# Own buffers and earlier loads for the last two chunks of a two-layer transformer's final projection

**Profile.** How to read it: one execution, slowest core, us unless ns; L and a number is a source line. 1 busy time by engine, 2 the same in 40 slices (tenths; PEclk the granted TensorE clock), 3 DMA queues, 4 the chain that set the end, 5 groups by cost and what they waited for, 6 DMA issues and landing times.

```text
span 2059.0 us, 27353 instructions
## 1 busy us (share of the span) xinstructions
PE 1960.8 (95%) x10480; PEld 847.7 (41%) x10480; DVE 1316.9 (64%) x1709; ACT 977.4 (47%) x1913; POOL 434.6 (21%) x688
## 2 busy tenths in 40 slices
PE   6999999999999999999999899999999999999995
PEld 4444434333333333333333344444345555555432
DVE  4774645668999999999991223232448888888611
ACT  1010101027887888788886312111017777777730
POOL 2101111011121211112122302000003444444520
PEclk9999999989999999999999899999989999999998
DMA  6656673362233442345401344242253666657324
GB/s 218 162 149 159 168 183 98 113 154 48 48 52 50 73 67 49 51 79 93 80 12 68 98 140 127 88 148 77 102 96 59 96 96 97 93 103 130 89 67 153
DMA packets 152050, 207.55 MB, mean 101 GB/s; under 512 B 25712, under 2 KB 96368, under 8 KB 149872
## 3 DMA queue, kind: packets, MB, share of 16 engines
q1 hardware_dynamic: 120736, 145.16, 32.2%
q0 software_dynamic: 29696, 60.35, 11.9%
q10 hardware_dynamic: 1488, 0.29, 0.1%
HBM read 131.25 MB, written 73.40 MB: 99 GB/s over the span
## 4 chain that ended last, share of the span: by engine, by line
PE 83%; DVE 6%; DMA 5%; issue 2%; ACT 2%; POOL 1%; ACTq 0%; SPq 0%; DVEq 0%; POOLq 0%
PE pair L1282 25%; PE bank L1613 18%; PE pair L1546 17%; PE bank L1592 10%; PE bank L1282 9%; DVE mx L1198 5%; PE pair L1288 2%; DMA q_parts<-arena 1%; PE pair L1428 1%; PE bank L1297 1%; DMA bqk<-in_bqk 1%; ACT arena L904 1%; DMA bd4s<-in_bd 1%; DMA res<-arena 1%; DMA arena<-rden 1%
## 5 line engine op out<-in xcount | busy, mean ns | idle before, releaser
L1198 DVE TENSOR_REDUCE mx<-pair 128x2 f32<-128x1024 f32 (+2 forms) x840 | 894.5, 1104 | 134.0 <-PE pair L1546 67.8
L904 ACT ACTIVATE arena<-bank 128x512 f32<-128x512 f32 (+1 forms) x1084 | 563.3, 588 | 207.6 <-PE bank L1592 203.3
L904 ACT ACTIVATE prx<-bank 128x512 f32<-128x512 f32 (+1 forms) x539 | 285.3, 587 | 88.2 <-PE bank L1592 87.2
L1282 PE MATMUL pair<-arena,wqkv 128*128 128x512 f32 x512 | 249.6, 628 | 8.8 <-DVE arena L1129 6.7
L703 POOL DMA_DIRECT2D ctx<-cx x256 | 125.4, 496 | 584.3 <-ACT cx L794 582.9
L1592 PE MATMUL bank<-qst_first,kst_first 50*128 50x512 f32 (+2 forms) x628 | 231.5, 448 | 4.0 <-ACT prx L904 3.7
L1592 PE MATMUL bank<-qst_third,kst_third 50*128 50x512 f32 (+3 forms) x560 | 200.3, 437 | 2.9 <-ACT arena L904 2.2
L1592 PE MATMUL bank<-qst_second,kst_second 50*128 50x512 f32 (+3 forms) x560 | 201.8, 437 | 0.3
L1613 PE MATMUL bank<-arena 128*32 128x512 f32 (+3 forms) x1632 | 199.6, 569 | 1.7 <-POOL arena L696 1.2
L862 ACT ACTIVATE arena<-pair,bqk 128x512 fp32r<-128x512 f32 x64 | 43.9, 687 | 331.2 <-PE pair L1282 305.6
L1546 PE MATMUL pair<-kst_second,qst_second 48*128 48x512 f32 (+3 forms) x560 | 189.4, 444 | 7.8 <-DVE mx L1198 7.8
(11 more groups left out here) (154 smaller groups left out, 2082.0 us busy)
## 6 DMA issues: line engine op xcount, KB each, us to landing
q_parts<-arena SPq DMA_DIRECT2D x32, 512.0 KB, 3.3
k_parts<-arena SPq DMA_DIRECT2D x32, 512.0 KB, 2.8
v_ones<-arena SPq DMA_DIRECT2D x32, 512.0 KB, 3.3
arena<-v_ones SPq DMA_DIRECT2D x22, 512.0 KB, 10.4
qst_first<-q_parts SPq DMA_DIRECT2D x72, 128.0 KB, 4.1
kst_first<-k_parts SPq DMA_DIRECT2D x72, 128.0 KB, 7.0
wo<-code_halves POOLq DMA_DIRECT2D x8, 1024.0 KB, 6.2
prx<-code_halves POOLq DMA_DIRECT2D x8, 1024.0 KB, 5.8
```

The costliest lines, as they stand in the source:

```text
L904: act.activation(o, banks[ring_use(l, score_place(l, 4 * n + k))[0]][:, off:], ACT.Exp, scale=SCALE)\
L1198: ins = dve.reduce_max(mx[:, it % 2, half, 2 * side:2 * side + 2, qt:qt + 1], pair[n % 2][:, :, at:at + w], AX)
L1282: last = pe.matmul(o, a, b, start=start and n == 0, stop=stop and n == len(pairs) - 1)
```

**Timings so far.**

| what | us |
|---|---|
| measured time, median of 3 | 2059.18 |
| the profiled execution's own time, and its span | 2060.9, 2059.0 |
| TensorE busy in the whole span | 1960.8 (95%) |
| second pair of tiles of chunks 0 and 1 mixed (begin of the second addition) | 1978.95 |
| first half's contexts of the last step out of the bank (begin, length on ScalarE) | 1968.82, 0.60 |
| last weighing of values on TensorE ends | 2003.73 |
| second half's contexts of the last step out of the bank (begin, length) | 2003.80, 0.60 |
| matmuls of chunk 2 (begin, length) | 2023.52, 15.65 |
| matmuls of chunk 3 (begin, length) | 2041.72, 14.00 |

**Reference program.**

```python
x  = x + attn0(layernorm(x)) + ffn0(layernorm(x))
xn = layernorm(x)
scores = jnp.einsum('bhqd,bhkd->bhqk', q, k) / math.sqrt(hd)
scores = jnp.where(causal, scores, -jnp.inf)
att = jax.nn.softmax(scores, axis=-1)
out = jnp.einsum('bhqk,bhkd->bhqd', att, v)
out = out.transpose(0, 2, 1, 3).reshape(b, l, d)
attn1 = out @ Wo.T + bo
x  = x + attn1 + ffn1(xn)
```

**Patch.** Chunk 2 gets the place of the weights `wqkv`, which the attention uses as its second stage buffer, and chunk 3 that of the third stage buffer and `w4`; all three are free once the steps before the last have been weighed. SyncE loads the residual rows of both chunks as soon as those places are free, and, after the stores of the second pair of tiles, the contexts and reciprocals of chunk 2 and three of the four k slices of chunk 3. The last slice of chunk 3, and the last denominators with their reciprocals, are carried by SyncE with semaphores of their own; GpSimd no longer stores these denominators. GpSimd's denominators and reciprocals of the last two steps are moved ahead of the last masks, and VectorE's reciprocals come one tile earlier. The banks of chunks 2 and 3 are swapped. `place(l, i)` is the number of the chunk's buffers, and `unused` the wait until they are free.

```diff
-        def chunk_place(at):
-            fr = Layout(at)
+        def chunk_place(at, on=arena):
+            fr = Layout(at, on=on)
             return (fr.take(KT * CHUNK).rearrange("p (k t) -> p k t", k=KT),
                     fr.take(KT * CHUNK).rearrange("p (k t) -> p k t", k=KT),
                     fr.take(TT * DIM).rearrange("p (t d) -> p t d", t=TT))
 
-        cxn, rdr, xb = zip(chunk_place(EARLY), (*chunk_place(0)[:2], wo[:, 0]))
+        cxn, rdr, xb = zip(chunk_place(EARLY), (*chunk_place(0)[:2], wo[:, 0]), chunk_place(0, flat),
+                           (*chunk_place(STAGE)[:2], w4[:, :, :]))
...
-            return TT + i if i < 2 else t if i == 2 else TT + t
+            return TT + i if i < 2 else TT + t if i == 2 else t
...
         project_place = lambda l, i, t: 2 * t + i if l == 2 and i < 2 else TT * i + t
-        place = lambda l, i: i % 2 if l == 2 else 0
+        place = lambda l, i: i if l == 2 else 0
...
-        def context_loads(eng, l, i):
-
-            S, pl, a = F[l], l - 1, place(l, i)
-            b, c = i // NCH, i % NCH
-            if i > a:
-                eng.wait_ge(S["x1"], START + TT * (i if l < 2 else NCH))
-            src = ctxd[pl][b * DIM:(b + 1) * DIM, c * CHUNK:(c + 1) * CHUNK]
-            eng.wait_ge(A[pl][f"rden_out{c}"], DMA * QUADS * (b + 1))
-            eng.dma_start(cxn[a], src.rearrange("(k p) t -> p k t", p=P)).then_inc(chunk_sem(l, "ctx", i), DMA)
-
-        def reciprocal_loads(eng, l, i):
+        def unused(eng, l, i):
+
+            if l == 2 and i >= NCH:
+                eng.wait_ge(A[1]["pv_done"], START + len(GROUPS[1]) * (STEPS - NCH + i - 2))
+            elif l < 2 and i:
+                eng.wait_ge(F[l]["x1"], START + TT * i)
+
+        def context_loads(eng, l, i, ks=(0, KT)):
 
             pl, a = l - 1, place(l, i)
             b, c = i // NCH, i % NCH
-            eng.wait_ge(A[pl][f"rden_out{c}"], DMA * QUADS * (b + 1))
-            for k in range(KT):
+            unused(eng, l, i)
+            src = ctxd[pl][b * DIM + ks[0] * P:b * DIM + ks[1] * P, c * CHUNK:(c + 1) * CHUNK]
+            eng.wait_ge(A[pl][f"rden_out{c}"], DMA * (QUADS * b + QUADS * ks[1] // KT))
+            eng.dma_start(cxn[a][:, ks[0]:ks[1]], src.rearrange("(k p) t -> p k t", p=P)).then_inc(chunk_sem(l, "ctx", i), DMA)
+
+        def reciprocal_loads(eng, l, i, ks=(0, KT)):
+
+            pl, a = l - 1, place(l, i)
+            b, c = i // NCH, i % NCH
+            eng.wait_ge(A[pl][f"rden_out{c}"], DMA * (QUADS * b + QUADS * ks[1] // KT))
+            for k in range(*ks):
                 h = P // HD
                 src = rdend[pl][c, b * HEADS + k * h:b * HEADS + (k + 1) * h, :]
                 eng.dma_start(rdr[a][:, k], src.unsqueeze(1).to_broadcast([h, HD, CHUNK]))\
...
-            if l == 2 and i > 1:
-                eng.wait_ge(S[f"out{a}"], START + DMA * TT * (i // 2))
-            elif l < 2:
+            if l == 2:
+                unused(eng, l, i)
+            else:
...
-            def out_stores(i):
-                for t in range(TT):
-                    sp.wait_ge(S["x_ready"], START + (2 * t + i + 1 if i < 2 else TT * i + t + 1))
-                    sp.dma_start(out[i * CHUNK + t * P:i * CHUNK + (t + 1) * P, :], xb[place(2, i)][:, t])\
-                      .then_inc(S[f"out{place(2, i)}"], DMA)
-
-            for i in range(NCH):
-                out_stores(i)
+            def out_store(i, t):
+                sp.wait_ge(S["x_ready"], START + project_place(2, i, t) + 1)
+                sp.dma_start(out[i * CHUNK + t * P:i * CHUNK + (t + 1) * P, :], xb[place(2, i)][:, t])\
+                  .then_inc(S[f"out{i % 2}"], DMA)
+
             for i in range(NCH, CHUNKS):
                 row_loads(sp, 2, i)
+            for t in range(TT):
+                for i in range(NCH):
+                    out_store(i, t)
+                if t == 1:
+                    context_loads(sp, 2, 2)
+                    reciprocal_loads(sp, 2, 2)
+                    context_loads(sp, 2, 3, (0, KT - 1))
+                    reciprocal_loads(sp, 2, 3, (0, KT - 1))
+
+            it, qh = STEPS - 1, QHS - 1
+            heads = slice(it * QUAD, (it + 1) * QUAD)
+            dense = lambda d: d[qh, heads, :].rearrange("r (a t) -> (r a) t", t=DW)
+            sp.wait_ge(A[1]["cx"], START + 2 * STEPS)
+            sp.dma_start(dend[1][qh, heads, :], cx[HD:P:32, qh]).then_inc(S["tail_den"], DMA)
+            sp.wait_ge(S["tail_den"], START + DMA)
+            sp.dma_start(dni[:, qh], dense(dend[1])).then_inc(S["tail_dni"], DMA)
+            sp.wait_ge(A[1]["cx_out1"], DMA * (5 * it + QUAD))
+            k = KT - 1
+            src = ctxd[1][(BATCH - 1) * DIM + k * P:BATCH * DIM, qh * CHUNK:(qh + 1) * CHUNK]
+            sp.dma_start(cxn[3][:, k], src).then_inc(S["tail_ctx"], DMA)
+            sp.wait_ge(A[1]["rden1"], START + STEPS)
+            sp.dma_start(dense(rdend[1]), dno[:, qh]).then_inc(S["tail_rden"], DMA)
+            sp.wait_ge(A[1]["rden_out1"], DMA * it)
+            sp.wait_ge(S["tail_rden"], START + DMA)
+            h = P // HD
+            src = rdend[1][qh, BATCH * HEADS - h:BATCH * HEADS, :]
+            sp.dma_start(rdr[3][:, k], src.unsqueeze(1).to_broadcast([h, HD, CHUNK])).then_inc(S["tail_ctx"], DMA)
             for i in range(NCH, CHUNKS):
-                context_loads(sp, 2, i)
-                reciprocal_loads(sp, 2, i)
-            for i in range(NCH, CHUNKS):
-                out_stores(i)
+                for t in range(TT):
+                    out_store(i, t)
             for c in range(NCH):
...
+                    tail = l and it == STEPS - 1 and qh
...
-                    pool.dma_start(dend[l][qh, it * QUAD:(it + 1) * QUAD, :], cx[HD:P:32, qh])\
-                        .then_inc(S[f"cx_out{qh}"], DMA)
+                    if not tail:
+                        pool.dma_start(dend[l][qh, it * QUAD:(it + 1) * QUAD, :], cx[HD:P:32, qh])\
+                            .then_inc(S[f"cx_out{qh}"], DMA)
...
                 masks(last, diagonals[0])
+                denominators(last - 1, 0)
                 context_store(last - 1, 1)
-                denominators(last - 1, 0)
                 context_store(last, 0)
                 denominators(last - 1, 1)
-                masks(last, diagonals[1][:2])
                 denominators(last, 0)
-                masks(last, diagonals[1][2:])
                 reciprocal_store(last - 1, 1)
                 reciprocal_store(last, 0)
                 if l == 0:
                     context_loads(pool, 1, 1)
                     reciprocal_loads(pool, 1, 1)
+                masks(last, diagonals[1])
                 context_store(last, 1)
-                pool.wait_ge(S["cx_out1"], 5 * DMA * STEPS)
-                pool.dma_start(dni[:, 1], dense(dend[l], last, 1)).then_inc(S["den1"], DMA)
-                reciprocal_store(last, 1)
+                if l == 0:
+                    pool.wait_ge(S["cx_out1"], 5 * DMA * STEPS)
+                    pool.dma_start(dni[:, 1], dense(dend[l], last, 1)).then_inc(S["den1"], DMA)
+                    reciprocal_store(last, 1)
...
-                dve.wait_ge(chunk_sem(l, "ctx", i), DMA * (1 + KT) * (turn(l, i) + 1))
-                dve.tensor_tensor(cxn[a], cxn[a], rdr[a], ALU.mult).then_inc(S["ctx_n"], 1)
+                if ks[0]:
+                    dve.wait_ge(S["tail_ctx"], START + 2 * DMA)
+                else:
+                    dve.wait_ge(chunk_sem(l, "ctx", i), DMA * (1 + ks[1]) * (turn(l, i) + 1))
+                dve.tensor_tensor(cxn[a][:, ks[0]:ks[1]], cxn[a][:, ks[0]:ks[1]], rdr[a][:, ks[0]:ks[1]], ALU.mult)\
+                   .then_inc(S["ctx_n"], 1)
...
                 def reciprocals(it, qh):
-                    dve.wait_ge(S[f"den{qh}"], DMA * (it + 1))
+                    if l and it == STEPS - 1 and qh:
+                        dve.wait_ge(F[2]["tail_dni"], START + DMA)
+                    else:
+                        dve.wait_ge(S[f"den{qh}"], DMA * (it + 1))
...
+                    if t == 0:
+                        reciprocals(STEPS - 2, 0)
                     if t == 1:
-                        reciprocals(STEPS - 2, 0)
-                    if t == 2:
                         reciprocals(STEPS - 2, 1)
+                        if l:
+                            reciprocals(STEPS - 1, 0)
+                    if l and t == 2:
+                        context(2, 2, 2)
                 if l == 0:
                     opening(1)
-                for qh in range(QHS):
-                    reciprocals(STEPS - 1, qh)
-                    if l and qh == 0:
-                        context(2, 2, 0)
-                if l:
-                    for i in range(NCH, CHUNKS):
-                        mix(2, i, i % 2, tiles=range(TT - 1))
-                        if i + 1 < CHUNKS:
-                            context(2, i + 1, (i + 1) % 2)
-                        mix(2, i, i % 2, tiles=range(TT - 1, TT))
```

(24 more changed lines are left out.)

**After the run.** New time over old: 0.9916, so faster.

The changed kernel takes 2043.16 us, the median of 5 runs (2039.24 to 2059.13); the kernel before takes 2061.39 us, the median of 5 (2059.01 to 2067.39). The ratio is 0.9916, with a 95% interval of 0.9887 to 0.9945: faster, by less than was forecast, and 0.16 us above the upper end of the range. These are times of whole executions; in every run of either kernel the time is 1.7 to 1.9 us longer than its span (2043.16 us for a span of 2041.4).

A forecast was written before the change was run, and what follows sets the result against it. The prediction took TensorE, finishing batch 1's last projection, as the bound: 2003.75, plus twice 14.02 us of matmuls, 0.69 us for the last addition and 2.5 us to the end, is 2035.0; about 1 us of gap makes 2036, range 2033.5 to 2043.

The forecast's parts named there:

- the end of the program: After the last addition: 2.5 us from there to the end of the span, the closing term of the sum.
- the waits in the tail: TensorE after its last weighing: 19.79 us ahead of chunk 2's matmuls, then another wait for chunk 3; both nearly vanish.
- two times 14.02 us of matmuls: Projection of chunks 2 and 3 on TensorE after the last weighing: twice 14.02 us in the sum.
- The last denominators hidden behind chunk 2's matmuls: Chunk 3's last slice, denominators and reciprocals ready at 2016 to 2019, while chunk 2's matmuls last until 2017.8.
- a gap of 0 to 2 us: TensorE's wait between the matmuls of chunks 2 and 3, entered in the sum as about 1 us.
- The 2.81 us: Old tail: the time taken for the reciprocals to come back, used to expect 2 to 3 us per small transfer.
- TensorE goes on at 2003.75: End of the last attention step: chunk 2's loads land near 1995, so its matmuls start at 2003.75 without a wait.
- VectorE standing at the reciprocals or at chunk 2's product: Inside the last step: holds up mixing and tile releases, hands back all 23 us, 2064 us; slower had chance 0.02.

**Why the direction and the mechanism were right and the time was missed.**

The main cause of the measured outcome is that TensorE no longer stands between the last attention step and the two last chunks. From the end of the last weighing to the last addition it took 52.1 us before and 27.7 us in every trace of the changed kernel: 24.4 us less, of which 19.79 and 2.55 us are waits of TensorE. What was lost against the forecast is mostly one term: the last step itself became 4.1 to 5.4 us longer, and where this was tried apart the residual rows loaded inside it did it.

The forecast of 2036 us and the median of 2043.16 us are 7.2 us apart. The step accounts for 4.1 us of them (5.4 at most), the end of the program for 1.2 us, and taking a span for a measured time for 1.8 us; against that the projection of the last two chunks came out 1.4 us shorter than forecast. The 1.5 us left are less than what the begin of the last step moves from trace to trace.

- **Faster, because the waits in the tail go: right.** The forecast had chunk 2 following the last weighing with no wait, and two times 14.02 us of matmuls. Measured are 14.00 and 13.90 us, back to back, where TensorE had waited 19.79 and 2.55 us and had run chunk 2 in 15.65 us. How the 24.4 us divide among own buffers, earlier loads, SyncE carrying the last denominators and VectorE's new order was tried only for two parts: the early residual rows alone shortened this part by 4.2 us, and loading chunk 3 in slices is worth 9.7 us.
- **The last denominators hidden behind chunk 2's matmuls, with a gap of 0 to 2 us: right, and the gap is nil.** In the changed kernel's trace denominators out, back, reciprocals and the last broadcast load run from 2026.02 to 2036.83, in 1.7, 1.9, 2.5 and 4.3 us from the issue of each to what waited for it, where the forecast had 2 to 3 us for each of the first three and 3 to 5 us for the last; chunk 3 is wanted at 2039.10. By these terms the forecast's sum begins at 2014 and not at 2016, which changes nothing. What it left out of the kernel before is a link of 10.6 us: having issued the load back of the denominators, GpSimd stood until VectorE took the last reciprocals at 2023.29, behind its product for chunk 2. The 2.81 us that the forecast read as their coming back are their store. With chunk 3 loaded whole behind the denominators TensorE stood 7.97 us and the time from last weighing to last addition was 37.4 us, so the slices are worth about 9.7 us of the 24.4 us there. The median then was 2044.89 us, 5.0 us above the changed kernel's 2039.93 us on the same chip.
- **"TensorE goes on at 2003.75": this step failed.** That is, the sum took the last attention step over unaltered from the trace of before. The forecast looked at the new loads only for when they would land, and not for what they would slow; for the residual rows it had no term at all. In the changed kernel chunk 3's megabyte goes out amid the four broadcast loads of chunk 1's reciprocals; these then need 9.7 us instead of 4.5 us from the last issue to landing, VectorE's product for chunk 1 waits 10.44 us instead of 5.35 us, TensorE stands 2.28 us and runs eight matmuls in 5.40 instead of 3.70 us. The step, from the begin of chunk 0's product to the end of the last weighing, takes 61.5 us before and 65.6 us after. Put into the kernel before by themselves, the early rows brought the same 10.43 us wait and 65.3 us for the step, with no other part of the change present. Chunk 3's rows alone brought 10.07 us and 66.1 us. With both rows loaded 24 and 17 us later, some 10 us behind the landing of the reciprocals, and nothing else moved, three traces show waits of 5.21 to 5.79 us and steps of 61.5, 60.0 and 61.6 us. DMAs started from different engines "interleave with each other, regardless of the engine that started them", says the Trainium skill, page "DMA: Bandwidth & Descriptors", section "Issuing engines are not separate DMA queues"; the traces agree, the rows being issued by SyncE and the reciprocals by GpSimd, at 9.7 for 4.5 us.
- **A loss of the same size has a second form, and its mechanism is open.** In three of the seven traces with early rows (those of either chunk or both loaded as soon as their places were free) the reciprocal load was on time or 2 us late, but the first 30 us of the step had a granted clock of 0.72, against 0.94 to 1.00 in the four traces without early rows, the kernel before among them. All three had chunk 2's rows early. In the two of them that had chunk 3's rows early too, the step before was weighed later for it, so that these rows went out behind the reciprocal loads and mostly missed them. All seven steps with early rows lie between 65.3 and 66.9 us, all four without between 60.0 and 61.6 us. That chunk 3's rows cost some 4 us where they meet the reciprocal loads is shown, by four traces, one of them with nothing else of the change in it. That chunk 2's early rows bring the long stretch at the half clock about is only a count, three of six traces with them against none of five without.
- **The end of the program: off by 1.2 us.** The forecast had 2.5 us from the end of the last addition to the end of the span, as before; it is 3.7 us. The last store is issued just behind the last addition in either kernel and lands 3.2 us later instead of 2.0 us. In all eight traces where it is slow, an 8 KB transfer of a queue that the profile calls "instruction" begins 1.83 us after that issue and runs beside the store's last packets. In the three where it takes 2.0 us (the kernel before, the early rows alone, chunk 3 loaded whole) such a transfer begins only 3.6 to 3.9 us after the issue. No run moved the one against the other, so this is a match in eleven traces and no more.
- **The span taken for the time: off by 1.8 us.** The sum ends at the end of the span, and the metric is the measured time. The trace of before had a span of 2059.0 us and its execution took 2060.9 us; that its span lies near the median time of 2059.18 us is chance.
- **The absolute time moves more than the range allowed for.** The forecast of 2036 us hung on one trace with a span of 2059.0 us. At the begin of the last step the other traces stand between 2.4 us ahead of it and 17.5 us behind. The change isn't what puts them there: three traces of the changed kernel alone are at −2.4, +5.0 and +17.5 us, and in the last TensorE took 16.0 us longer for the same 10145 matmuls than in the kernel before, at a granted clock of 0.97 for 0.98. The changed kernel's other medians are 2039.93 and 2038.77 us, both inside the forecast range of 2033.5 to 2043, with ratios of 0.9886. So it is chance on which side of 2043 us, 0.16 us away, the first median fell; the step that failed isn't. All 15 runs of the changed kernel have a mean of 2042.4 us and all 44 of the kernel before 2062.6 us, 20.3 us apart; the stages of its three traces sum to −24.4 + 4.1 (to 5.4) + 1.2 = −19.1 to −17.8 us. The 16 runs with the rows of both chunks loaded later have a mean of 2037.8 us; single runs spread by about 5 us, so that by the times alone the 4.6 us between this kernel and the changed one are hardly clear of noise. It is the traces that show them.
- **Named as the risk, and not met:** VectorE standing at the reciprocals or at chunk 2's product. In the changed kernel's first trace it did wait 4.37 us for chunk 2's reciprocals and added chunk 0's last tile only at 2019.72, but no matmul waited for that.

**What to carry to other kernels.**

When a load is moved forward into a stage that has none to spare, look up which transfer of that stage has somebody waiting for it, and add what a shared megabyte costs it; here 5 us on a broadcast load, 4 us on TensorE, for rows that nobody read until some 70 us later. The first moment at which a buffer is free is not always the best one: placed some 10 us behind the landing of the last critical load, the same two loads cost the step nothing in three traces. And in a kernel whose clock varies from run to run, set the stages of two traces against each other, from mark to mark, before reading anything out of the difference of their spans.

**What the runs showed of the hardware that was not expected.**

- A load of 1 MB issued 0.9 us after the first of four broadcast loads (256 KB written each) doubled their time from the last issue to landing, from 4.5 us to between 9.3 and 10.1 us in four traces; issued 3.0 us after the first, behind the last of them, it left 4.8 us in one trace and 6.5 us in another.
- TensorE fell to the half clock, 1.2 GHz, while it was at work. These are the windows (us, then busy time and number of TensorE's matmuls, its weight loads, VectorE, ScalarE and GpSimd, then granted clock, DMA share, GB/s) over the step's first 30 us, of the kernel before and then of the changed kernel in its second trace:

```profile
1942.00:1972.00 30.00, 27.57 (x143) 11.42 (x143) 6.35 (x7) 16.07 (x35) 14.16 (x24) 0.94 0.26 77
```

```profile
1940.00:1970.00 30.00, 28.90 (x129) 11.52 (x131) 5.82 (x5) 13.51 (x30) 13.79 (x19) 0.72 0.46 142
```

  It was busy 28.90 of 30 us with the clock at 0.72. The last idle time ahead of the fall was 0.39 us, and the same place had 0.40 us in the kernel before, where the clock didn't fall.
- After 19.79 us of idleness the first matmuls run at the half clock; chunk 2 took 15.65 us for 14.00 us. So removing a long wait gave back 1.65 us beside its length.
- The same last store of 256 KB landed 3.2 us after its issue in eight traces and 2.0 us in three; in the eight, an 8 KB transfer of the instruction queue ran beside its last packets.
